# Five attention weight chunks scaled by VectorE shuffles and GpSimd multiplies, with the first loads joined and halved

## The chip, the cores and the metric

The kernel runs on the eight cores of one Trainium2 chip, one batch element to a core, with no exchange between cores. The metric is the device time in microseconds (us) of the slowest core. KB is 1024 bytes.

## The reference

One decoder layer on x of 128 tokens by 256 columns per core: attention with block-scaled weights, a recurrent mixing with a second input, and a mixture of eight small experts.

```
def _mxfp4_matmul(x, codes, scales, block_size=32):
    w = codes * jnp.repeat(scales, block_size, axis=0)
    return x @ w
...
q = _mxfp4_matmul(x, wq_codes, wq_scales) + bq      # 256 -> 16 heads of 128; k, v alike
attn = jax.nn.softmax(einsum('bqhd,bkhd->bhqk', q, k) / sqrt(128))
out = einsum('bhqk,bkhd->bqhd', attn, v)
return _mxfp4_matmul(out, wo_codes, wo_scales) + bo
...
x = x + attention(layernorm(x))
x = x + wkv(time_decay, time_first, layernorm(x), ctx)     # k = layernorm(x), v = ctx, scan over tokens
x = x + ffn(layernorm(x))   # expert: silu(x @ W1) * (x @ Wg) @ W2; one shared, top 3 of 7 routed
```

All is float32. Each row of scales belongs to 32 rows of a weight matrix, so each chunk of weights has to be multiplied by scales that are repeated over 32 partitions.

## The kernel before

**Chunks.** The weights come as 28 chunks of 128x1024 (512 KB), sixteen for the attention and twelve for the experts. `LOADS` gives the attention's order: chunks 0 to 4 are Q, K, V of head group 0 and Q, K of group 1; then for each later group its V, the output weights O of the group before, and Q, K of the group after; so (1,V) is chunk 5, (0,O) 6, (2,Q) 7, (2,K) 8, (2,V) 9, (1,O) 10, (3,Q) 11, (3,K) 12, (3,V) 13, (2,O) 14 and (3,O) 15. Chunk i goes to the buffer `w_st[i % 14]`. SyncE (SP) issues all DMAs in program order. A chunk from the fifteenth on waits until its buffer is free.

**Scaling a chunk.** The scales lie in two tables, `sc0` and `sc1`, each made of a rounded part and the rest. TensorE multiplies a table by a matrix `spread` of zeros and ones (`spread_scales`, one 128x512 matmul for each half of a chunk), which writes the scales, repeated over 32 partitions, to a PSUM bank; VectorE then multiplies the half of the chunk by that bank (`scale`, L483). A semaphore `row_mul` counts halves; TensorE waits on it before a projection and before it writes a bank again.

**The attention's loop.** `for g in range(4)`: TensorE projects Q and K of the group in float32 (`project_T`), does scores, transposes the probabilities of the group before (`probs_T`), attends (`attend`), projects the output of the group before that (`project_out`), and projects V (`project_v`). V, and all the experts' weights, are used split: ScalarE casts a chunk to a rounded part `w_s..h` (`high_part`, L355), GpSimd (POOL) subtracts it to get the rest `w_s..l` (`low_part`, L287), and `project_v` makes three passes, the last of which waits for the rest (`w_lo`). VectorE follows its own order of `queries`, `scale`, `keys`, `softmax_max`, `outputs` and `softmax_norm`.

**GpSimd's list.** After set-up, GpSimd does the low parts of (0,V), (1,V), (2,V), of two experts' chunks, of (3,V), of three more experts' chunks, and then the reciprocal square root of the second layer norm (`rstd_of(1)`, L282), for which the whole kernel waits. Its instructions run in this order, whichever is ready first.

**Warming.** TensorE does matmuls with no use ahead of the first (`WARM_START`, 8 of 128x128, L764), between the first scale matmuls and the transposes of the normalised x (`WARM_X1`, 10, L770), and later in two places (L760).

Of the kernel before, what the change touches and what calls it, by code (L numbers as in the profile page):

```python
# [7 lines left out]
ALU = mybir.AluOpType  # L8
# [23 lines left out]
TABLE = FFN // 2  # L32
# [3 lines left out]
RING = 12  # L36
# [18 lines left out]
WARM_START, WARM_X1, WARM_X2, WARM_KEYS = 8, 10, 9, 20  # L55
# [31 lines left out]
def decoder_layer(nc, x_in, ctx_in, weights, scales, consts, rows, out):  # L87
    with ExitStack() as stack:
# [13 lines left out]
        x = sb("x", [P, D])  # L102
        ctxT = sb("ctxT", [P, KT, S])
        cst = sb("cst", [P, C_ALL])
        row = sb("row", [P, R_ALL])
        ident = sb("ident", [P, P])
        spread = sb("spread", [P, P // 2, BLK], F32R)
        sc_raw = [sb(f"sc_raw{i}", [P, HALF]) for i in range(2)]
# [24 lines left out]
        y, dinv = sb("y", [P, KT, S]), sb("dinv", [P, KT, S])  # L133
# [34 lines left out]
        x_ld, ctx_ld, cst_ld, row_ld = (sem(n) for n in ("x_ld", "ctx_ld", "cst_ld", "row_ld"))  # L168
        sc_ld = [sem(f"sc_ld{i}") for i in range(2)]
# [7 lines left out]
        bc_psum, row_mul, w_hi, w_lo, bq_s = (sem(n) for n in ("bc_psum", "row_mul", "w_hi", "w_lo", "bq_s"))  # L177
# [33 lines left out]
        def loaded(eng, i):  # L211
            eng.wait_ge(w_ld[i % STAGE], 16 * (i // STAGE + 1))
# [39 lines left out]
        @block.sync  # L252
        def _(sp):
            sp.dma_start(sc_raw[0][:], scales[0]).then_inc(sc_ld[0], 16)
            sp.dma_start(x[:], x_in).then_inc(x_ld, 16)
            for i in range(FFN + NFFN):
# [7 lines left out]
                if i == 0:  # L264
                    sp.dma_start(cst[:], consts).then_inc(cst_ld, 16)
                elif i == 2:
                    sp.dma_start(sc_raw[1][:], scales[1]).then_inc(sc_ld[1], 16)
                elif i == 4:
                    sp.dma_start(row[:], rows.broadcast_to([P, R_ALL])).then_inc(row_ld, 16)
# [8 lines left out]
        def _(pool):  # L278
# [13 lines left out]

            pool.memset(ident[:], 0.0).then_inc(pool_cst, 1)
# [19 lines left out]
            pool.wait_ge(cst_ld, 16)  # L313
# [8 lines left out]
            pool.wait_ge(row_ld, 16)  # L322
# [24 lines left out]
        def _(act):  # L347
            def high_part(i):
                if i < NG:
                    scaled(act, i, V)  # L350
                else:
                    loaded(act, FFN + i - NG)
                if i >= RING:
                    act.wait_ge(v_psum, i - RING + 1)
                act.copy(parts_of(i)[0][:], whole(i)[:]).then_inc(w_hi, 1)  # L355
# [28 lines left out]
            act.wait_ge(sc_ld[0], 16)  # L384
# [5 lines left out]
            act.wait_ge(cst_ld, 16)  # L390
# [4 lines left out]
            act.wait_ge(sc_ld[1], 16)  # L395
# [55 lines left out]
        def _(dve):  # L451
# [79 lines left out]
            dve.wait_ge(x_ld, 16)  # L531
            layernorm(0, x[:], lambda: None, low_scales)
# [5 lines left out]
            dve.wait_ge(cst_ld, 16)  # L538
# [120 lines left out]
        def _(pe):  # L659
# [23 lines left out]
            def spread_scales(g, m):  # L683
                c, n = load_of(g, m), P // BLK
                if c > 2:
# [6 lines left out]
                    scaled(pe, *LOADS[last])  # L692
# [85 lines left out]
            for g in range(NG):  # L778
# [14 lines left out]
                if g < NG - 1:  # L793
# [145 lines left out]
```

## Time and profile before

| | us |
|---|---|
| median of 3 runs (range) | 91.29 (90.01 to 93.08) |
| the profiled execution, its own time | 91.07 |
| its span on the slowest core, core 2 | 89.0 |
| spans of the eight cores | 87.4 to 89.0 |
| TensorE busy on core 2 | 82.2 (92%) |
| GpSimd busy on core 2 | 48.0 (54%) |
| VectorE busy on core 2 | 57.5 (65%) |

The span runs from a core's first to its last instruction; the time is 2.07 us more than the slowest core's span, which is what lies around it. Busy shares are averages over stages: up to about 57 us the kernel is in the attention, then in the recurrent part, and from 66 us in the experts. Times in the views below are us from the start of a core's span. Core 5 is shown beside core 2, since the two are the slowest and differ in how they start.

### The profile page before, as it was taken

What the parts mean: (1) busy time and instruction counts of PE and PEld (TensorE: products, weight loads), DVE (VectorE), ACT (ScalarE), POOL (GpSimd) and SP (SyncE); (2) the same over time, 40 slices, a digit from 0 to 9 for tenths busy, and PEclk for the clock granted to TensorE, in tenths of its full rate; (3) what the DMA queues carried; (4) which work ended last, traced back from release to release, by engine and by line L of the source; (5) the groups of instructions that cost most, each with busy time, mean ns of one, the idle gap of its engine ahead of it and who ended that gap; (6) DMA issues with size and microseconds to landing.
All of it is one profiled execution on the core that took longest, in us unless ns stands there. A gap on an engine that the chain in (4) does not pass through costs nothing.

```text
span 89.0 us, 1465 instructions; the slowest of 8 cores (87.4 to 89.0 us)
## 1 busy us (share of the span) xinstructions
PE 82.2 (92%) x501; PEld 72.6 (82%) x501; DVE 57.5 (65%) x126; ACT 38.7 (43%) x91; POOL 48.0 (54%) x42
## 2 busy tenths in 40 slices
PE   2979999999789999999999989999999989999980
PEld 2959999899669999989989849868888677988970
DVE  2164359868969868597882943449926899537540
ACT  6020043335433607048987649529512833432500
POOL 4017930892081003700999999429987999980000
PEclk9999999999999999999999999999999999999999
DMA  2779999999999999999950599300000000000001
GB/s 23 227 154 283 299 325 356 320 315 360 325 346 346 343 330 296 317 291 298 309 225 22 122 291 387 151 0 0 0 0 0 0 0 0 0 7 0 0 0 59
DMA packets 5046, 15.85 MB, mean 178 GB/s; under 512 B 688, under 2 KB 1200, under 8 KB 5040
## 3 DMA queue, kind: packets, MB, share of 16 engines
q1 hardware_dynamic: 5040, 15.77, 55.8%
q8 instruction: 4, 0.07, 0.3%
q14 instruction: 2, 0.02, 0.1%
HBM read 15.64 MB, written 0.13 MB: 177 GB/s over the span
## 4 chain that ended last, share of the span: by engine, by line
PE 74%; DVE 14%; DMA 4%; issue 3%; ACT 1%; POOL 1%; DVEq 0%; ACTq 0%
PE q_ps L709 8%; PE bc_ps L696 7%; PE w_ps L752 7%; PE w_ps L673 6%; PE k_ps L709 6%; PE bc_ps L760 5%; PE v_ps L673 5%; PE w_ps L770 4%; DMA sc_raw<-scales 4%; DVE w_st L483 4%; PE t_ps L742 4%; PE s_ps L726 4%; PE q_ps L673 3%; PE bc_ps L673 3%; PE k_ps L673 2%
## 5 line engine op out<-in xcount | busy, mean ns | idle before, releaser
L483 DVE TENSOR_TENSOR w_st<-w_st,bc_ps 128x512 f32<-128x512 f32 x26 | 16.6, 680 | 2.9 <-PE bc_ps L696 1.8
L696 PE MATMUL bc_ps<-sc,spread 128*128 128x512 f32 x26 | 9.8, 458 | 1.5 <-DVE w_st L483 0.9
L287 POOL TENSOR_TENSOR w_s2l<-w_st,w_s2h 128x1024 fp32r<-128x1024 f32 x2 | 4.8, 2388 | 7.8 <-ACT w_s2h L355 7.8
L366 ACT ACTIVATE s_ps<-s_ps,nmx 128x128 f32<-128x128 f32 x14 | 4.7, 339 | 9.5 <-DVE nmx L501 8.5
L709 PEld LDWEIGHTS q_ps<-xnf,w_st 128*128 128x128 f32 x64 | 7.8, 191 | 0.3
L752 PE MATMUL w_ps<-w_st,oT 128*128 128x256 f32 x32 | 7.9, 379 | 0.0
L709 PEld LDWEIGHTS k_ps<-xnf,w_st 128*128 128x128 f32 x64 | 7.7, 192 | 0.3
L709 PE MATMUL k_ps<-xnf,w_st 128*128 128x128 f32 x64 | 7.8, 275 | 0.0
L709 PE MATMUL q_ps<-xnf,w_st 128*128 128x128 f32 x64 | 7.8, 275 | 0.0
L760 PE MATMUL bc_ps<-sc,spread 128*128 128x512 f32 x29 | 7.2, 400 | 0.0
L287 POOL TENSOR_TENSOR w_s1l<-w_st,w_s1h 128x1024 fp32r<-128x1024 f32 x2 | 4.8, 2383 | 4.2 <-ACT w_s1h L355 4.2
L287 POOL TENSOR_TENSOR w_s0l<-w_st,w_s0h 128x1024 fp32r<-128x1024 f32 x2 | 4.8, 2394 | 3.2 <-ACT w_s0h L355 3.2
L760 PEld LDWEIGHTS bc_ps<-sc,spread 128*128 128x128 f32 x29 | 5.4, 188 | 1.1
L752 PEld LDWEIGHTS w_ps<-w_st,oT 128*128 128x128 f32 x32 | 5.7, 190 | 0.6
L696 PEld LDWEIGHTS bc_ps<-sc,spread 128*128 128x128 f32 x26 | 4.2, 200 | 2.2 <-issue 2.1
L764 PE MATMUL bc_ps<-ident 128*128 128x128 f32 x16 | 3.8, 431 | 1.7 <-POOL ident L297 1.7
L282 POOL TENSOR_TENSOR rstd<-veps,mhalf 128x1 f32<-128x1 f32 x3 | 1.7, 558 | 6.8 <-DVE veps L461 6.8
L287 POOL TENSOR_TENSOR w_s4l<-w_st,w_s4h 128x1024 fp32r<-128x1024 f32 x1 | 2.4, 2376 | 5.2 <-ACT w_s4h L355 5.2
L764 PEld LDWEIGHTS bc_ps<-ident 128*128 128x128 f32 x16 | 3.5, 330 | 1.7 <-POOL ident L297 1.7
L287 POOL TENSOR_TENSOR w_s3l<-w_st,w_s3h 128x1024 fp32r<-128x1024 f32 x2 | 4.8, 2384 | 0.0
L770 PEld LDWEIGHTS w_ps<-ident 128*128 128x128 f32 x20 | 4.2, 310 | 0.2
L770 PE MATMUL w_ps<-ident 128*128 128x128 f32 x20 | 4.0, 390 | 0.0
(259 smaller groups left out, 202.4 us busy)
## 6 DMA issues: line engine op xcount, KB each, us to landing
w_st<-weights SPq DMA_DIRECT2D x28, 512.0 KB, 13.3
sc_raw<-scales SPq DMA_DIRECT2D x2, 256.0 KB, 6.7
row<-rows SPq DMA_DIRECT2D x1, 135.0 KB, 12.5
x<-x_in SPq DMA_DIRECT2D x1, 128.0 KB, 3.5
ctxT<-ctx_in SPq DMA_DIRECT2D x1, 128.0 KB, 16.8
out<-x SPq DMA_DIRECT2D x1, 128.0 KB, 1.7
cst<-consts SPq DMA_DIRECT2D x1, 33.0 KB, 6.4
```

The costliest lines, as they stand in the source:

```text
L287: pool.tensor_tensor(lo[:], whole(i)[:], hi[:].bitcast(F32), ALU.subtract).then_inc(w_lo, 1)
L366: a = act.activation(at, at, ACT.Exp, bias=nmx[:, i:i + 1], accum_out=rsum[:, i:i + 1])
L483: dve.tensor_tensor(half, half, spread_banks(c)[k][:], mult).then_inc(row_mul, 1)
L673: mm = pe.matmul(out_, l[a], r[b], start=start and n == i == 0, stop=stop and n == len(passes) - 1 and i == len(pairs) - 1)
L696: pe.matmul(spread_banks(c)[k][:], lhs, sc[c // TABLE][:], start=True, stop=True).then_inc(bc_psum, 1)
L709: mm = pe.matmul(ps[:, i * S:(i + 1) * S], w[:, at:at + DH], xnf[:, kt], start=kt == 0, stop=kt == KT - 1)
L726: mm = pe.matmul(scores_at(g, i), qT[:, i], kT[:, i], start=True, stop=True)
L742: mm = pe.matmul(o[:, i - some.start], v_sb[g % 2][:, i], pT[:, i], start=True, stop=True)
L752: mm = pe.matmul(w_ps[:, 0:D], oT[g % 2][:, i], w[:, at[i]:at[i] + D], start=False, stop=g == NG - 1 and i == GH - 1)
L760: pe.matmul(bc_ps[1][:], lhs, sc[0][:], start=True, stop=True)
L764: pe.matmul(bc_ps[1][:, 0:P], ident[:], ident[:], start=True, stop=True)
L770: pe.matmul(w_ps[:, 0:P], ident[:], ident[:], start=True, stop=True)
```

## The change

Five of the sixteen attention chunks, `SHUFFLED = [(1,O), (3,Q), (3,K), (2,O), (3,O)]`, no longer use TensorE for their scales. Their scale rows are loaded as `rows_in` (128x512); VectorE copies one row of each block of 32 partitions over the block (`shuffle`, two 128x512 stream shuffles a chunk, into one of two buffers `over`), and GpSimd multiplies the whole 128x1024 chunk in place. GpSimd waits for `shuffled`, VectorE for `pool_mul` before it writes an `over` buffer again. The loads of x and of the first table are one DMA (`first`, 128x768, 384 KB); the second table, the constants and the bias rows, which were 128 repeats of one row in DRAM, are one DMA (`second`, 128x848, 424 KB) ahead of chunk 2; chunks 0 and 1 come in halves with a semaphore each; `rows_in` (256 KB) is loaded after chunk 3. `WARM_START` goes from 8 to 11 and `WARM_X1` from 10 to 2. `RING`, the number of split buffers, goes from 12 to 11. The scaling of (0,O) moves to the banks `s_ps` and `w_ps`, and the matmul that puts x into `w_ps` moves from group 1 to group 2.

```diff
+SHUFFLED = [(1, O), (3, Q), (3, K), (2, O), (3, O)]
+SPREADS = [l for l in LOADS if l not in SHUFFLED]
-RING = 12
+RING = 11
-WARM_START, WARM_X1, WARM_X2, WARM_KEYS = 8, 10, 9, 20
+WARM_START, WARM_X1, WARM_X2, WARM_KEYS = 11, 2, 9, 20
...
         @block.gpsimd
+            def scale(g, m):
+                n, w = SHUFFLED.index((g, m)), stage(load_of(g, m))
+                loaded(pool, load_of(g, m))
+                pool.wait_ge(shuffled, 2 * (n + 1))
+                pool.tensor_tensor(w[:], w[:], over[n % 2][:], ALU.mult).then_inc(pool_mul, 1)
...
             low_part(1)
+            scale(1, O)
+            scale(3, Q)
+            scale(3, K)
             low_part(2)
+            scale(2, O)
+            scale(3, O)
             low_parts(0, LOW_V3)
...
         @block.vector
+            def shuffle(g, m):
+                n = SHUFFLED.index((g, m))
+                need(dve, pool_mul, n - 1)
+                for k in range(2):
+                    dve.stream_shuffle(over[n % 2][:, k * HALF:(k + 1) * HALF], rows_in[:],
+                                       [2 * n + k] * BLK).then_inc(shuffled, 1)
...
         def spread_banks(c):
-            return {1: (s_ps, w_ps), 2: (v_ps, t_ps), 4: (w_ps, t_ps)}.get(c, tuple(bc_ps))
+            return {1: (s_ps, w_ps), 2: (v_ps, t_ps), 4: (w_ps, t_ps), 6: (s_ps, w_ps)}.get(c, tuple(bc_ps))
...
         def scores(g):
                 need(pe, p_norm, g)
+                if g == 1:
+                    scaled(pe, 0, O)
```

SyncE's queue from the start, before: `sc_raw` are the raw tables, `cst` the constants, `row` the bias rows.

```order
L254 DMA sc_raw0<-scales 128x512
L255 DMA x<-x_in 128x256
L263 DMA w_st0<-weights 128x1024
L265 DMA cst<-consts 128x66
L263 DMA w_st1<-weights 128x1024
L263 DMA w_st2<-weights 128x1024
L267 DMA sc_raw1<-scales 128x512
L263 DMA w_st3<-weights 128x1024
L263 DMA w_st4<-weights 128x1024
L269 DMA row<-rows 128x270
L263 DMA w_st5<-weights 128x1024
```

The same queue of the changed kernel:

```order
L268 DMA first<-first_in 128x768
L272 DMA w_st0<-weights 128x512 x2
L272 DMA w_st1<-weights 128x512 x2
L273 DMA second<-second_in 128x848
L281 DMA w_st2<-weights 128x1024
L281 DMA w_st3<-weights 128x1024
L283 DMA rows_in<-rows_dram 128x512
L281 DMA w_st4<-weights 128x1024
L281 DMA w_st5<-weights 128x1024
```

The second table and the bias rows now stand ahead of chunk 2 (`w_st2`), and the shuffled scales ahead of chunk 4.

VectorE from the scaling of (2,K) in group 1 to the keys of group 2, before: `rinv` and `probs` are the softmax norm of group 1, `qT` the queries.

```order
L483 TENSOR_TENSOR w_st8<-w_st8,bc_ps0 128x512
L483 TENSOR_TENSOR w_st8<-w_st8,bc_ps1 128x512
L511 RECIPROCAL rinv<-rsum 128x4
L517 TENSOR_TENSOR probs<-s_ps,rinv 128x512
L489 SCALAR_TENSOR_TENSOR qT<-q_ps,bq 128x512
L483 TENSOR_TENSOR w_st9<-w_st9,bc_ps0 128x512
L483 TENSOR_TENSOR w_st9<-w_st9,bc_ps1 128x512
L495 TENSOR_TENSOR kT<-k_ps,cst 128x512
```

The same stretch of the changed kernel:

```order
L511 TENSOR_TENSOR w_st8<-w_st8,bc_ps0 128x512
L511 TENSOR_TENSOR w_st8<-w_st8,bc_ps1 128x512
L517 STREAM_SHUFFLE over1<-rows_in 128x512 x2
L546 RECIPROCAL rinv<-rsum 128x4
L552 TENSOR_TENSOR probs<-s_ps,rinv 128x512
L524 SCALAR_TENSOR_TENSOR qT<-q_ps,bq 128x512
L511 TENSOR_TENSOR w_st9<-w_st9,bc_ps0 128x512
L511 TENSOR_TENSOR w_st9<-w_st9,bc_ps1 128x512
L517 STREAM_SHUFFLE over0<-rows_in 128x512 x2
L530 TENSOR_TENSOR kT<-k_ps,second 128x512
```

The two shuffles for (3,Q) stand ahead of the norm of group 1, and those for (3,K) ahead of the keys of group 2; those for (1,O) stand in the same way ahead of the norm of group 0, and those for (2,O) and (3,O) on the two sides of the norm of group 2.

GpSimd from the low part of (1,V) to that of (3,V), before:

```order
L287 TENSOR_TENSOR w_s1l<-w_st5,w_s1h 128x1024
L287 TENSOR_TENSOR w_s2l<-w_st9,w_s2h 128x1024
L287 TENSOR_TENSOR w_s4l<-w_st2,w_s4h 128x1024
L287 TENSOR_TENSOR w_s5l<-w_st3,w_s5h 128x1024
L287 TENSOR_TENSOR w_s3l<-w_st13,w_s3h 128x1024
```

The same stretch of the changed kernel:

```order
L301 TENSOR_TENSOR w_s1l<-w_st5,w_s1h 128x1024
L311 TENSOR_TENSOR w_st10<-w_st10,over0 128x1024
L311 TENSOR_TENSOR w_st11<-w_st11,over1 128x1024
L311 TENSOR_TENSOR w_st12<-w_st12,over0 128x1024
L301 TENSOR_TENSOR w_s2l<-w_st9,w_s2h 128x1024
L311 TENSOR_TENSOR w_st0<-w_st0,over1 128x1024
L311 TENSOR_TENSOR w_st1<-w_st1,over0 128x1024
L301 TENSOR_TENSOR w_s4l<-w_st2,w_s4h 128x1024
L301 TENSOR_TENSOR w_s5l<-w_st3,w_s5h 128x1024
L301 TENSOR_TENSOR w_s3l<-w_st13,w_s3h 128x1024
```

Five multiplies stand between the low parts; in both kernels the low parts of three more chunks (`w_s6l`, `w_s7l`, `w_s8l`) and then `rstd` follow.

## Rows read from the trace of the kernel before

**Rows 1.** The page: span, and busy time of each engine.

```profile
span 89.0 us, 1465 instructions; the slowest of 8 cores (87.4 to 89.0 us)
PE 82.2 (92%) x501; PEld 72.6 (82%) x501; DVE 57.5 (65%) x126; ACT 38.7 (43%) x91; POOL 48.0 (54%) x42
```

**Rows 2.** Span and granted clock of two of the cores.

```profile
core 2: 89.0 us, clock 1.000
...
core 5: 88.7 us, clock 1.000
```

**Rows 3.** Timeline of TensorE, the second warming: core 2, then core 5.

```profile
7.06 4.02 PE L770 MATMUL w_ps<-ident 128*128 128x128 f32 x20
6.59 2.39 PE L770 MATMUL w_ps<-ident 128*128 128x128 f32 x20
```

**Rows 4.** Timeline of VectorE on core 5: start us, us, instruction, idle time before it.

```profile
11.86 0.69 DVE L483 TENSOR_TENSOR w_st<-w_st,s_ps 128x512 f32<-128x512 f32 x1 [1.46 <-DMA w_st<-weights]
...
13.63 0.69 DVE L483 TENSOR_TENSOR w_st<-w_st,v_ps 128x512 f32<-128x512 f32 x1 [0.49 <-DMA w_st<-weights]
14.23 0.68 DVE L483 TENSOR_TENSOR w_st<-w_st,t_ps 128x512 f32<-128x512 f32 x1
...
20.44 0.18 DVE L511 RECIPROCAL rinv<-rsum 128x4 f32<-128x4 f32 x1 [0.38 <-ACT s_ps L366]
20.65 0.69 DVE L517 TENSOR_TENSOR probs<-s_ps,rinv 128x512 f32<-128x512 f32 x1
21.26 0.68 DVE L489 SCALAR_TENSOR_TENSOR qT<-q_ps,bq 128x512 f32<-128x512 f32 x1
...
27.87 0.69 DVE L526 TENSOR_TENSOR oT<-t_ps,cst 128x512 f32<-128x512 f32 x1
28.48 1.27 DVE L483 TENSOR_TENSOR w_st<-w_st,bc_ps 128x512 f32<-128x512 f32 x2
```

**Rows 5.** Core 5, the DMAs of the second table and of chunk 3: issue, landing.

```profile
L267 SPq DMA_DIRECT2D sc_raw<-scales x1: 429/429/429, 3.6 to 3.6; - x1
...
DMA to landing us min/median/max: 10.7/10.7/10.7
L263 SPq DMA_DIRECT2D w_st<-weights x1: 1183/1183/1183, 4.0 to 4.0; - x1
...
DMA to landing us min/median/max: 11.5/11.5/11.5
```

**Rows 6.** Timeline of GpSimd on core 5, from the low part of (1,V).

```profile
24.35 2.37 POOL L287 TENSOR_TENSOR w_s1l<-w_st,w_s1h 128x1024 fp32r<-128x1024 f32 x1 [3.77 <-ACT w_s1h L355]
34.55 2.37 POOL L287 TENSOR_TENSOR w_s2l<-w_st,w_s2h 128x1024 fp32r<-128x1024 f32 x1 [7.83 <-ACT w_s2h L355]
42.15 2.39 POOL L287 TENSOR_TENSOR w_s4l<-w_st,w_s4h 128x1024 fp32r<-128x1024 f32 x1 [5.23 <-ACT w_s4h L355]
...
53.81 2.38 POOL L287 TENSOR_TENSOR w_s8l<-w_st,w_s8h 128x1024 fp32r<-128x1024 f32 x1
57.42 0.57 POOL L282 TENSOR_TENSOR rstd<-veps,mhalf 128x1 f32<-128x1 f32 x1 [1.23 <-DVE veps L461]
```

**Rows 7.** Timeline of TensorE on core 5, the last pass of the last V projection.

```profile
50.24 0.62 PE L673 MATMUL v_ps<-w_s3l,xnTh 128*128 128x512 f32 x2
```

**Rows 8.** Groups on core 2: scale matmuls; a multiply and an addition of GpSimd.

```profile
L696 PE MATMUL bc_ps<-sc,spread 128*128 128x512 f32 x26 | 9.8, 458 | 1.5 <-DVE w_st L483 0.9
L340 POOL TENSOR_TENSOR own_ev<-own_e,ctxT 128x256 f32<-128x256 f32 x1 | 0.7, 749 | 0.0
L323 POOL TENSOR_TENSOR x<-x,row 128x256 f32<-128x256 f32 x1 | 0.7, 729 | 0.0
```

**Rows 9.** Timeline of VectorE, core 1: an operation from memory to memory, and the next.

```profile
6.72 0.41 DVE L465 TENSOR_SCALAR lnx<-x,mv,rstd 128x256 f32<-128x256 f32 x1 [0.67 <-POOL rstd L282]
7.05 1.28 DVE L483 TENSOR_TENSOR w_st<-w_st,bc_ps 128x512 f32<-128x512 f32 x2
```

**Rows 10.** Timeline of VectorE on core 0, the scaling of chunk 2.

```profile
11.93 0.69 DVE L483 TENSOR_TENSOR w_st<-w_st,v_ps 128x512 f32<-128x512 f32 x1
```

More of the change, by code:

```diff
@@ L84, in down_load, with decoder_layer @@
     return DOWN_AT[e // 2]
-def decoder_layer(nc, x_in, ctx_in, weights, scales, consts, rows, out):
+def decoder_layer(nc, first_in, second_in, rows_dram, ctx_in, weights, out):
     with ExitStack() as stack:
@@ L100, in tiles @@
             return t.rearrange("p (k c) -> p k c", k=KT)
-        x = sb("x", [P, D])
+        first = sb("first", [P, D + HALF])
+        second = sb("second", [P, HALF + C_ALL + R_ALL])
+        rows_in = sb("rows_in", [P, HALF])
+        over = [sb(f"over{i}", [P, CHUNK]) for i in range(2)]
+        x, sc_raw = first[:, 0:D], [first[:, D:], second[:, 0:HALF]]
+        cst, row = second[:, HALF:HALF + C_ALL], second[:, HALF + C_ALL:]
         ctxT = sb("ctxT", [P, KT, S])
-        cst = sb("cst", [P, C_ALL])
-        row = sb("row", [P, R_ALL])
         ident = sb("ident", [P, P])
         spread = sb("spread", [P, P // 2, BLK], F32R)
-        sc_raw = [sb(f"sc_raw{i}", [P, HALF]) for i in range(2)]
         sc = [sb(f"sc{i}", [P, HALF], F32R) for i in range(2)]
@@ L253, in _ @@
         def _(sp):
-            sp.dma_start(sc_raw[0][:], scales[0]).then_inc(sc_ld[0], 16)
-            sp.dma_start(x[:], x_in).then_inc(x_ld, 16)
-            for i in range(FFN + NFFN):
+            sp.dma_start(first[:], first_in).then_inc(first_ld, 16)
+            for i in range(HALVED):
+                for k in range(2):
+                    at = slice(k * HALF, (k + 1) * HALF)
+                    sp.dma_start(stage(i)[:, at], weights[i][:, at]).then_inc(half_ld[i][k], 16)
+            sp.dma_start(second[:], second_in).then_inc(second_ld, 16)
+            for i in range(HALVED, FFN + NFFN):
                 last = i - STAGE
@@ L263, in _ @@
                 sp.dma_start(stage(i)[:], weights[i]).then_inc(w_ld[i % STAGE], 16)
[L264 to L269, printed above, removed]
+                if i == load_of(1, Q):
+                    sp.dma_start(rows_in[:], rows_dram).then_inc(rows_ld, 16)
                 elif i == load_of(2, V):
@@ L537, in _ @@
             scale(0, V)
-            dve.wait_ge(cst_ld, 16)
+            dve.wait_ge(second_ld, 16)
             dve.wait_ge(bq_s, 1)
@@ L545, in _ @@
                     scale(g, V)
+                if g == 2:
+                    shuffle(3, K)
                 keys(g)
-                if g:
-                    scale(g - 1, O)
-                if g < NG - 1:
+                if g == 1:
+                    scale(0, O)
+                if g < 2:
                     scale(g + 1, Q)
@@ L553, in _ @@
                     outputs(g - 1)
-                if g < NG - 1:
+                if g < 2:
                     scale(g + 1, K)
-                else:
-                    scale(g, O)
+                if g == 0:
+                    dve.wait_ge(rows_ld, 16)
+                    shuffle(1, O)
+                elif g == 1:
+                    shuffle(3, Q)
+                elif g == 2:
+                    shuffle(2, O)
                 softmax_norm(g)
+                if g == 2:
+                    shuffle(3, O)
             softmax_norm(NG)
@@ L935 @@
     out = nc.dram_tensor("out", (S, D), mb.dt.from_np(a["x"].dtype), kind="ExternalOutput").ap()
-    decoder_layer(nc, t["x_in"], t["ctx_in"], t["weights"], t["scales"], t["consts"], t["rows"], out)
+    decoder_layer(nc, t["first_in"], t["second_in"], t["rows_dram"], t["ctx_in"], t["weights"], out)
     r = run_bass_kernel_spmd(nc, arrays, core_ids=list(range(NB)))
```

75 lines of the change are left out of this document (44 added, 31 removed).

## The prediction

> **What bounds the kernel now.** I read the page first, then the cores, then the timelines engine by engine. The page says TensorE: it is busy for 92% of the span [rows 1]. That share invites the reading that any matmul taken out is time gained, so I looked for what TensorE waits on, and at which moment each core's chain starts.
>
> At the start there are two covers for TensorE. On core 2 the second warming ran from 7.06 for 4.02 us, on core 5 from 6.59 for only 2.39 us, for the same 20 passes [rows 3]. The granted clock reads 1.000 for both cores [rows 2], but the passes of core 2 took about the time of the lower level, 1.2 GHz, for most of that stretch; warming held TensorE there until 11.1 us. On core 5 it is the loads: VectorE waited for chunk 1 until 11.86 and for chunk 2 until 13.63 [rows 4]. Core 2 with its late clock and core 5 with its late loads are the two slowest cores, 89.0 and 88.7 us [rows 2].
>
> Call **s** the end of the scaling of chunk 2, (0,V). On core 5 it is 14.23 + 0.68 = 14.91 [rows 4]. VectorE does it ahead of the queries of group 0, so all that follows hangs on s. From s to the end of core 5's span are 88.7 - 14.9 = 73.8 us. I work on core 5, because the loads alone set its s.
>
> **The matmuls that go.** Ten scale matmuls leave TensorE (five chunks, two halves each). The 26 on `bc_ps` are busy for 9.8 us, 0.38 each [rows 8], but busy spans overlap; they follow each other at about half of their 0.46 mean, 0.23 us, so some 2.3 us of TensorE's path are freed, plus the places where a bank had to be waited for. All of it lies in groups 2 and 3. TensorE would come to the last pass of the last V projection at about 49.0 where it came at 50.24 [rows 7], if nothing else held it. The question is what comes last there instead.
>
> **The loads.** Ahead of and with chunk 2 the queue moved 256 + 128 + 512 + 33 + 512 + 512 = 1953 KB; now it is 384 + 3 x 512 + 424 = 2344 KB, 391 KB more. Nothing waits for the second table that early; chunk 2 is waited for. On core 5 the second table landed at 3.6 + 10.7 = 14.3 with 2209 KB, and chunk 3 at 4.0 + 11.5 = 15.5 with 2721 KB [rows 5]. At 2344 KB that gives 14.3 + 1.2 x 135/512 = 14.6, and s = 14.6 + 1.28 = 15.9: 1.0 us later. The lower bound is no delay at all (the 128 repeats of one short row are gone from the queue): s stays 14.9. The upper bound is 391 KB at the pace of chunks 1 to 2 on this core, 512 KB in 1.8 us: 1.4 us. I take 15.9. Halving chunks 0 and 1 lets VectorE begin their first halves earlier, about 0.6 us for each; it still waits for chunk 2 afterwards, so that is worth nothing. The eight fewer warming matmuls take 1.8 us (at 0.11 a pass) to 3.1 us (at 0.19) off TensorE's start, and that is covered too: TensorE would be through K of group 0 at 13.1 to 13.9 us and then wait for s. On a core like 2 this does remove a late start and leaves what the loads say. With the three additional matmuls at the front the late clock should disturb no core any more.
>
> **VectorE, from s to the shuffles that GpSimd needs.** From s to the norm of group 0 went 20.44 - 14.91 = 5.5 us, 0.38 of it waiting for ScalarE [rows 4]. The two shuffles for (1,O) now stand ahead of that norm. No row shows a shuffle. The nearest is VectorE's 128x512 multiply, started every 0.60 us (13.63 to 14.23), and I take that: it is the same shape. The lower bound is an operation from memory to memory, 128x256 in 0.33 us from start to start [rows 9], or some 0.46 for 128x512; the upper bound, if it took two passes over the data, 1.2. So the pair costs 1.2 less the 0.38: the norm of group 0 starts at s + 6.35. From there I find no wait left on VectorE: 19 operations of 0.60 (queries, two for (1,V), keys, two for (0,O), two for (2,Q), maximum, outputs, two for (2,K), two shuffles for (3,Q), queries, two for (2,V), two shuffles for (3,K)) are 11.4, and two norms of 20.44 to 21.26 = 0.82 are 1.64, together 13.0. What had been slack in group 1 is filled by shuffles, and TensorE's scores of group 1, which now also wait for (0,O) to be scaled, gain little. The scales for (3,K) are ready at s + 19.4, with s = 15.9 at 35.3 us.
>
> "VectorE: DVE Perf Modes" of the Trainium skill, in its perf-mode tier table, has a stream shuffle of 2048 float32 columns at about 2400 ns in its only mode; for 512 that is an estimate of 0.60, and with it the sum stays as it is. No run here shows one yet.
>
> **GpSimd.** A low part of 128x1024 starts every (53.81 - 42.15)/5 = 2.33 us when nothing is waited for [rows 6]. A multiply costs as much as an addition or subtraction: 749 and 729 ns for 128x256 [rows 8]. Five of them are 11.7 us. GpSimd had room on paper: it sat idle 7.83 us ahead of the low part of (2,V) and 5.23 ahead of the next [rows 6]. But the new multiplies can't use it all. (1,O) and (3,Q) fit in; (3,K) can't start ahead of s + 19.4. Behind it stand in GpSimd's own order, without a pause but 0.3 us for the shuffle of (2,O): (3,K), the low part of (2,V), (2,O), (3,O), the low parts of two experts' chunks, of (3,V) and of three more chunks, and then `rstd`. That is 10 x 2.33 + 0.3 = 23.6, so `rstd` starts at s + 43.0. It started at 57.42 - 14.91 = s + 42.5 before. The low part of (3,V), the seventh of the ten, ends at s + 36.0; the pass that needs it started at s + 35.3 [rows 7]. TensorE, which is there 2 us before that now, waits. Behind this pass it has 5.2 us of output projections, transposes and attention left, plus 0.9 for the statistics: s + 42.6, so GpSimd's three low parts for the experts end last by a little. This is the cost of the scaling that is moved: the queue behind the multiplies holds both the last V projection and the layer norm.
>
> After `rstd` nothing changes: 88.7 - 57.4 = 31.3 us. `RING` of 11 reuses buffers that were read long before, and the last of them waits for a projection that ScalarE waits for anyway; the price if that were wrong is one cast of 1.05 us that is not on the path. The later landings of the chunks that GpSimd multiplies are covered by its idle 2 us ahead of (3,Q) and (3,K).
>
> **The sum.** Span = s + 43.0 + 31.3 = s + 74.3, against s + 73.8 before: 0.5 lost in the attention and 1.0 lost at the start. With s = 15.9 it is 90.2; around the span lie 91.07 - 89.0 = 2.07 us, so 92.3 us. The profiled execution of before, 91.07, is 0.2 under the median of 91.29, so this is 1.0 to 1.2 us more. The forecast's own range is 91.2 (no delay of the loads) to 93.5 (the upper bound of the loads and of the small waits).
>
> **Rivals.** (1) *Faster: the loads are not late and shuffles are cheap.* The repeated row is gone and every core's chunk 2 is there as early as on core 0, which scaled it without waiting from 11.93 [rows 10], so s = 13.2 and the span 13.2 + 74.3 = 87.5; six shuffles at 0.46 take 0.8 more off the path to (3,K): 86.7, or 88.8 us. For it: core 0's loads show that the queue can be quicker than on core 5, and core 2's late clock can't return. Against it: the bytes ahead of chunk 2, which the queue moves in order. (2) *Slower: a shuffle costs more than a multiply of its shape.* Six of them lie on the path from s to (3,K). Each 0.1 us more is 0.6 in the end; at two passes it is 6 x 0.6 = 3.6 and 95.9 us. From 0.73 us a shuffle it is slower than 93.1. Nothing in the trace excludes it. (3) *Slower: GpSimd and VectorE stand in each other's way in memory.* VectorE's multiplies took one operand from PSUM; the shuffles read and write the memory that GpSimd works in. If GpSimd stood still during the two pairs behind (3,K), that would be 2.4 us and 94.7. The low parts, all between 2.34 and 2.41 us, ran beside VectorE's work of the old kind only and can't tell. "GPSIMD Engine Reference" of the Trainium skill, under Key points, has contention with VectorE instructions that run in a two-port mode or have two inputs in that memory; a shuffle has one, so by that rule this rival's price is 0 and the time 92.3; no run here shows it yet. (4) *The change does nothing at all for the end*: 91.1, within the forecast's range.
>
> **How the numbers follow.** Forecast with its range, (4) among it: 0.50. Rival (1): 0.23. Rival (2): 0.17. Rival (3): 0.10. About 2% is what a measurement of this kernel can tell from no change: faster is under 89.5, slower over 93.1. Rival (1) lies just under that bound, and I count 0.18 of it below and the rest within. Of the forecast 0.07 lies above 93.1, and of the two slower rivals all but 0.02. So faster 0.18, same 0.50, slower 0.32. A range that takes in rival (1) but for its lower half and rival (3), and leaves out most of rival (2)'s upper end, reaches from 88.8 to 95.3 and leaves out no more than 0.2.
>
> **What the profile after would show.** Right: VectorE waits for chunk 2 until about 14.6 on the slowest core; shuffles start every 0.60; GpSimd has no idle time from (3,K) to `rstd`; TensorE waits for `w_s3l` ahead of the last V projection's last pass, about 2 us; `rstd` starts about 43 us after s. Wrong: s under 14 on all cores; GpSimd idle ahead of `rstd`; shuffles over 0.7 us; low parts or multiplies of well over 2.4 us beside shuffles. If TensorE did not wait for `w_s3l`, the freed 2.3 us would show in full, and the forecast would be wrong in its main step.

## The result, and the profile after

The changed kernel takes 94.14 us (median of 7 runs, 93.02 to 94.98) where the kernel before takes 91.28 (7 runs, 90.01 to 93.08). The ratio is 1.0335, with a 95% interval of 1.0282 to 1.0387: slower by about 3%. The forecast was 92.3 us, slower by 1.1%. In several comparisons below, the cores of one die held a granted clock of about 0.81 for parts of the attention, whichever kernel ran; where a paragraph speaks of cores 0 to 3 alone, that is why.

The page of the profiled execution (94.26 us) answers to [rows 1]; the last line is TensorE's granted clock in 40 slices, in tenths.

```profile
span 92.5 us, 1439 instructions; the slowest of 8 cores (90.3 to 92.5 us)
...
PE 79.9 (86%) x481; PEld 68.9 (75%) x481; DVE 57.9 (63%) x136; ACT 38.6 (42%) x91; POOL 59.9 (65%) x47
...
PEclk9999997599999999999999858999999999999999
```

TensorE has 2.3 us less to do and the span is 3.5 us longer. The new thing is the last line: the clock has two dips. The cores, against [rows 2], where the two slowest read 1.000:

```profile
core 0: 90.3 us, clock 0.981
...
core 5: 92.5 us, clock 0.963
```

VectorE on core 5, against [rows 4] (start, us, instruction, idle time before it):

```profile
13.76 0.69 DVE L511 TENSOR_TENSOR w_st<-w_st,v_ps 128x512 f32<-128x512 f32 x1 [3.76 <-DMA w_st<-weights]
14.37 0.68 DVE L511 TENSOR_TENSOR w_st<-w_st,t_ps 128x512 f32<-128x512 f32 x1
...
21.19 0.73 DVE L517 STREAM_SHUFFLE over<-rows_in 128x512 f32<-128x512 f32 x1
...
21.82 0.74 DVE L517 STREAM_SHUFFLE over<-rows_in 128x512 f32<-128x512 f32 x1
22.46 0.16 DVE L546 RECIPROCAL rinv<-rsum 128x4 f32<-128x4 f32 x1
```

The scaling of chunk 2 ends at s = 14.37 + 0.68 = 15.05, where [rows 4] give 14.91. Shuffles follow each other every 0.63 us. The norm of group 0 starts at s + 7.4.

GpSimd on core 5, against [rows 6]: the multiply of (3,K), the low part of (3,V), the last low part, `rstd`.

```profile
36.35 2.35 POOL L311 TENSOR_TENSOR w_st<-w_st,over 128x1024 f32<-128x1024 f32 x1 [1.51 <-DVE over L517]
...
50.87 2.34 POOL L301 TENSOR_TENSOR w_s3l<-w_st,w_s3h 128x1024 fp32r<-128x1024 f32 x1
...
57.79 2.37 POOL L301 TENSOR_TENSOR w_s8l<-w_st,w_s8h 128x1024 fp32r<-128x1024 f32 x1
61.23 0.57 POOL L296 TENSOR_TENSOR rstd<-veps,mhalf 128x1 f32<-128x1 f32 x1 [1.07 <-DVE veps L486]
```

TensorE on core 5: the wait for chunk 2's banks, and the last pass of the last V projection, against [rows 7].

```profile
15.19 0.77 PE L740 MATMUL w_ps<-sc,spread 128*128 128x512 f32 x1 [2.62 <-DVE w_st L511]
...
53.26 1.22 PE L717 MATMUL v_ps<-w_s3l,xnTh 128*128 128x512 f32 x2 [2.53 <-POOL w_s3l L301]
```

The wait for `w_s3l` was foretold. The duration was not: the same two matmuls took 0.62 us in [rows 7] and 1.22 now. The windows of the same core say why; PEclk is the third column from the end.

```profile
core 5: us, PE busy (x) PEld busy (x) DVE busy (x) ACT busy (x) POOL busy (x), PEclk, DMA share, GB/s
...
14.00:16.00 2.00, 0.81 (x2) 0.50 (x2) 2.00 (x4) 0.92 (x1) 0.00 (x0) 0.78 1.03 344
16.00:18.00 2.00, 2.00 (x5) 1.49 (x5) 1.44 (x3) 0.65 (x2) 1.79 (x1) 0.50 0.97 309
...
52.00:54.00 2.00, 0.74 (x2) 0.65 (x3) 0.00 (x0) 0.00 (x0) 2.00 (x2) 0.67 1.06 410
54.00:56.00 2.00, 2.00 (x8) 1.50 (x6) 0.13 (x1) 0.79 (x2) 2.00 (x2) 0.50 0.82 260
```

Behind each of the two waits the clock is at 0.50, the lower level of 1.2 GHz. `rstd` therefore waits 1.07 us for TensorE's end of the attention, and not for GpSimd's list.

Over the seven executions, 56 core spans, the sizes separate by the mean clock of a core: 15 spans at 1.00, mean 89.4 us; 34 at 0.98, mean 90.7; 7 at 0.96, mean 92.3. The two executions in which no core is under 0.97 are the two shortest, 93.02 and 93.45. The time is that of the slowest of eight cores, so it needs only one core with two falls.

### The profile page after: what moved, and what is told of

It is laid out like the page before. It is cut to its first block, busy times and chain, and to the rows that moved or that the text cites. A ratio compares the mean times of both kernels' runs of the same rounds, so it can differ in the third digit from the quotient of the medians.

```text
span 92.5 us, 1439 instructions; the slowest of 8 cores (90.3 to 92.5 us)
## 1 busy us (share of the span) xinstructions
PE 79.9 (86%) x481; PEld 68.9 (75%) x481; DVE 57.9 (63%) x136; ACT 38.6 (42%) x91; POOL 59.9 (65%) x47
## 4 chain that ended last, share of the span: by engine, by line
PE 49%; DVE 16%; POOL 13%; DMA 11%; issue 5%; SPq 3%; ACT 0%; DVEq 0%; ACTq 0%; POOLq 0%
DMA w_st<-weights 11%; PE w_ps L798 6%; PE w_ps L717 6%; PE bc_ps L806 5%; PE v_ps L717 5%; POOL w_st L311 5%; DVE w_st L511 4%; PE s_ps L772 3%; PE q_ps L717 3%; PE bc_ps L717 3%; DVE over L517 3%; POOL w_s5l L301 3%; POOL w_s4l L301 3%; POOL w_s3l L301 2%; PE t_ps L788 2%
## 5 line engine op out<-in xcount | busy, mean ns | idle before, releaser
L311 POOL TENSOR_TENSOR w_st<-w_st,over 128x1024 f32<-128x1024 f32 x5 | 11.9, 2378 | 3.4 <-DVE over L517 3.4
L511 DVE TENSOR_TENSOR w_st<-w_st,bc_ps 128x512 f32<-128x512 f32 x14 | 9.0, 680 | 0.3 <-DMA w_st<-weights 0.3
L798 PE MATMUL w_ps<-w_st,oT 128*128 128x256 f32 x32 | 8.6, 405 | 0.0
L806 PE MATMUL bc_ps<-sc,spread 128*128 128x512 f32 x29 | 7.2, 401 | 0.0
L517 DVE STREAM_SHUFFLE over<-rows_in 128x512 f32<-128x512 f32 x10 | 6.9, 741 | 0.0
L806 PEld LDWEIGHTS bc_ps<-sc,spread 128*128 128x128 f32 x29 | 5.4, 188 | 1.1
L296 POOL TENSOR_TENSOR rstd<-veps,mhalf 128x1 f32<-128x1 f32 x3 | 2.2, 723 | 5.3 <-DVE veps L486 5.3
L740 PE MATMUL bc_ps<-sc,spread 128*128 128x512 f32 x14 | 5.0, 434 | 0.5 <-DVE w_st L511 0.5
L772 PEld LDWEIGHTS s_ps<-kT,qT 128*128 128x128 f32 x28 | 4.1, 208 | 1.8 <-issue 1.5
L772 PE MATMUL s_ps<-kT,qT 128*128 128x128 f32 x28 | 4.1, 289 | 1.1 <-DVE w_st L511 1.1
L301 POOL TENSOR_TENSOR w_s4l<-w_st,w_s4h 128x1024 fp32r<-128x1024 f32 x2 | 4.7, 2374 | 0.0
```

The costliest lines, as they stand in the source:

```text
L301: pool.tensor_tensor(lo[:], whole(i)[:], hi[:].bitcast(F32), ALU.subtract).then_inc(w_lo, 1)
L311: pool.tensor_tensor(w[:], w[:], over[n % 2][:], ALU.mult).then_inc(pool_mul, 1)
L517: dve.stream_shuffle(over[n % 2][:, k * HALF:(k + 1) * HALF], rows_in[:], [2 * n + k] * BLK).then_inc(shuffled, 1)
L740: pe.matmul(spread_banks(c)[k][:], lhs, sc[c // TABLE][:], start=True, stop=True).then_inc(bc_psum, 1)
L772: mm = pe.matmul(scores_at(g, i), qT[:, i], kT[:, i], start=True, stop=True)
L798: mm = pe.matmul(w_ps[:, 0:D], oT[g % 2][:, i], w[:, at[i]:at[i] + D], start=False, stop=g == NG - 1 and i == GH - 1)
```

## Experiments

The theory after the result: (A) the moved scaling makes TensorE wait 2.5 us for `w_s3l`, behind a GpSimd list that is about 1.1 us later than forecast (`w_s3l` ends at s + 37.1 on core 0, not s + 36.0), and (B) in that wait, and on some cores in the wait for chunk 2, TensorE's clock falls, and the work behind the wait is then on the path at half speed. Rivals: the time is GpSimd's queue alone and the clock is covered; or the moved scaling costs in itself.

### Does the clock cost anything?

**e1_warm.** Ten matmuls of no use where TensorE waits for `w_s3l`.

```diff
-                project_v(g)
+                project_v(g, lambda n: n == 1 and g == NG - 1 and keep_warm(10))
```

> The changed kernel with ten matmuls of no use put between the second and the third pass of the last V projection, where TensorE waits 2.5 us for the low part of (3,V). Theory A (GpSimd's queue holds TensorE, and the idle time lets its clock fall): the clock stays at 1.00 from 48 to 58 us, the last pass still starts with the low part, at about 51.0 on the quicker cores, and rstd starts about 1.0 us earlier than without (58.0 instead of 59.0, then bounded by GpSimd's last low part), 1.0 us off the time. Theory B (only GpSimd's queue counts, the clock is a side effect): no change within 0.3 us, since the low part of the last expert chunk ahead of rstd ends at 58.0 anyway. Theory C (VectorE is the bound): no change.

Measured: 93.09 us (92.5 to 94.35) beside 91.72 for before, 1.5% more (no interval), where the changed kernel is 3.35% above. TensorE on core 0 of this kernel, and GpSimd:

```profile
48.10 2.48 PE L806 MATMUL bc_ps<-sc,spread 128*128 128x512 f32 x10
50.84 0.74 PE L717 MATMUL v_ps<-w_s3l,xnTh 128*128 128x512 f32 x2 [0.26 <-POOL w_s3l L301]
```

```profile
55.35 2.41 POOL L301 TENSOR_TENSOR w_s8l<-w_st,w_s8h 128x1024 fp32r<-128x1024 f32 x1
57.69 0.60 POOL L296 TENSOR_TENSOR rstd<-veps,mhalf 128x1 f32<-128x1 f32 x1
```

The pass starts when it did, and `rstd` now follows GpSimd's list without idle time: at 57.69, where core 0 of the changed kernel has 59.01. Filling a wait that is no shorter is worth 1.0 to 1.3 us on a core. It doesn't reach the median in full, since the early fall stays (core 3).

**e12_warm2.** As e1_warm, and six matmuls where TensorE waits for chunk 2.

```diff
+                if g == 0:
+                    keep_warm(6)
                 if g < 2:
                     spread_scales(g + 1, Q)
```

> The changed kernel with six matmuls of no use behind the keys of group 0, where TensorE waits for chunk 2, and ten ahead of the last pass of the last V projection, where it waits for the low part of (3,V); no wait gets shorter, TensorE only does something in it. Theory (the loss beyond the forecast is TensorE's clock, which falls after both waits): granted clock 1.00 up to 60 us on cores whose die is not held lower by something else, rstd at s + 44.0 without idle time on GpSimd, spans s + 75.3, that is 89 to 90.5, a time of 91.0 to 92.3, a ratio to before of 1.00 to 1.015 where the changed kernel has 1.0335. Rival (the later time comes from GpSimd's queue alone and the clock's fall is covered): the time stays at 93.5 to 94.2.

Measured: 93.26 us (92.46 to 94.41) beside 92.41 for before, 0.9% more (no interval). On cores 0 to 3 all 24 spans of the six executions had a clock of 0.997 or more, with a mean of 89.5 us, where before had 87.7. That is the mean of the changed kernel's 15 spans without a fall, 89.4. In absolute time the expectation was missed, because cores 4 to 7 ran part of the attention at 0.81 in both kernels; the ratio, 1.009, lies where it was expected (1.00 to 1.015), but without an interval it carries little. The cores 0 to 3 carry the argument. B is a real cost and not the only one: without any fall 1.5 to 1.8 us a core remain (89.5 against 87.7 here; 89.4 against 87.9, the mean of the eight cores of before's profiled execution).

**e4_loads.** Of `second`, only the constants (33 KB) stay ahead of chunk 2; the table goes behind it, the bias rows behind chunk 5, and `rows_in` a chunk later.

```diff
-            sp.dma_start(second[:], second_in).then_inc(second_ld, 16)
+            sp.dma_start(second[:, HALF:HALF + C_ALL], second_in[:, HALF:HALF + C_ALL]).then_inc(second_ld, 16)
...
+                if i == load_of(0, V):
+                    sp.dma_start(second[:, 0:HALF], second_in[:, 0:HALF]).then_inc(table_ld, 16)
+                elif i == load_of(1, V):
+                    sp.dma_start(second[:, HALF + C_ALL:], second_in[:, HALF + C_ALL:]).then_inc(bias_ld, 16)
```

> The changed kernel with the second table behind chunk 2 and the bias rows behind chunk 5, so that only 33 KB of constants stand between chunks 1 and 2, and as many bytes ahead of chunk 2 as before the change. Theory A: chunk 2 is scaled 0.5 to 1.2 us earlier on each core, VectorE's wait for it is under 1.5 us, the clock does not fall at 14 to 20 us on any core, and the time is lower by 1.0 us plus what the fall costs on the core that is slowest, 1.0 us: 1 to 2 us. Rival (loads are not on the path, GpSimd's queue is): no change.

Measured: 91.52 us (91.22 to 92.95) beside 91.72: about level with before (no interval), where the changed kernel is 3% above; that is more than the 1 to 2 us expected. s is 12.2 to 12.5 on seven cores of the profiled execution and 13.9 on one, with a mean of 12.5 where the changed kernel has 14.1. The run also gives the best comparison for B, since two cores of one execution have the same wait and only one has a fall. Core 0, its timeline and a window:

```profile
49.43 0.73 PE L723 MATMUL v_ps<-w_s3l,xnTh 128*128 128x512 f32 x2 [2.48 <-POOL w_s3l L306]
...
56.30 0.60 POOL L301 TENSOR_TENSOR rstd<-veps,mhalf 128x1 f32<-128x1 f32 x1
```

```profile
52.00:54.00 2.00, 2.00 (x14) 1.85 (x13) 0.85 (x2) 2.00 (x3) 2.00 (x2) 1.00 0.47 186
```

Core 2 of the same execution:

```profile
50.35 0.74 PE L723 MATMUL v_ps<-w_s3l,xnTh 128*128 128x512 f32 x2 [2.52 <-POOL w_s3l L306]
...
58.49 0.57 POOL L301 TENSOR_TENSOR rstd<-veps,mhalf 128x1 f32<-128x1 f32 x1 [1.22 <-DVE veps L492]
```

```profile
52.00:54.00 2.00, 2.00 (x10) 1.55 (x9) 0.42 (x1) 0.99 (x3) 2.00 (x2) 0.50 0.67 229
```

From the pass to `rstd` it is 56.30 - 49.43 = 6.87 us at full clock and 58.49 - 50.35 = 8.14 with a fall: 1.27 us. It also shows that a wait of 2.5 us does not always bring a fall (cores 0, 1 and 3 had none). Why one core falls and another doesn't is not settled by these runs. "TensorE: Matmul & The Clock Gate" of the Trainium skill, Part 1, has the clock gated down to 1.2 GHz by missing activity and released by activity, at a moment that varies from run to run. The first part agrees with the fall to 0.50 behind core 2's wait of 2.52 us, but core 0 stayed at 1.00 behind 2.48; no run here measures how the moment of the release varies.

### The queue in front of `w_s3l`

**e2_low3 and e3_low3x.** The low part of (3,V) is moved ahead of those of two experts' chunks; in e3_low3x two experts' low parts also go behind `rstd`. The first new line is e2_low3's, the second e3_low3x's.

```diff
-LOW_V3, LOW_X2, LOW_Y = 2, 5, 7
+LOW_V3, LOW_X2, LOW_Y = 0, 5, 7
+LOW_V3, LOW_X2, LOW_Y = 0, 3, 5
```

> The changed kernel with the low part of (3,V) two places earlier in GpSimd's order, ahead of the two low parts of experts' chunks. Nothing else moves. Theory A: TensorE no longer waits for it, its clock does not fall, and TensorE is through the attention at about s + 39.5, but GpSimd's queue ahead of rstd is as long as before: rstd at s + 44.0 at the latest low part, so 1.0 us off the time. Theory B (the wait for the low part alone costs): 2.5 us off. Theory C (VectorE or the loads bound everything): no change.

> As the kernel with the low part of (3,V) two places earlier, and two of the five low parts of experts' chunks that stood ahead of rstd moved behind it. Theory A: both things for which GpSimd was late are gone; rstd starts about 3 us earlier than in the changed kernel, at about 56 us on the quicker cores, and the time is 91.2 us, or 1.5 lower if the later low parts stay hidden in the experts. Theory C: no change. If the experts' stage becomes longer, TensorE waits there for the last low parts.

e2_low3 measured 94.33 us (93.83 to 97.06) beside 91.72: the expected 1.0 us did not come. TensorE doesn't wait for `w_s3l` any more, but GpSimd's list ahead of `rstd` is as long as it was, so TensorE waits there; `rstd` starts at s + 44.5 on cores 0 to 3. Core 1, TensorE and windows:

```profile
60.00 0.69 PE L724 MATMUL k_ps<-ident,lnx 128*128 128x128 f32 x2 [3.49 <-DVE lnx L490]
```

```profile
60.00:62.00 2.00, 2.00 (x8) 1.81 (x9) 0.89 (x2) 1.27 (x6) 0.51 (x1) 0.50 0.00 0
62.00:64.00 2.00, 2.00 (x7) 1.61 (x7) 1.97 (x5) 2.00 (x3) 2.00 (x3) 0.50 0.00 0
```

The wait moved by one stage, to 3.49 us, and the fall with it, into the recurrent part. This is the clearest case of a wait that only changes its place.

e3_low3x measured 90.63 us (90.25 to 92.01) beside 91.72. On core 0:

```profile
52.03 2.37 POOL L301 TENSOR_TENSOR w_s6l<-w_st,w_s6h 128x1024 fp32r<-128x1024 f32 x1
55.68 0.57 POOL L296 TENSOR_TENSOR rstd<-veps,mhalf 128x1 f32<-128x1 f32 x1 [1.28 <-DVE veps L486]
```

Two low parts fewer stand ahead of `rstd`; it starts at s + 41.2 on cores 0 to 2 and at s + 41.8 on core 3, where the changed kernel has s + 45.1 (core 0), and TensorE's longest wait left is that for chunk 2, 1.4 us. Of the 3.9 us, about 1.1 are the fall. So A holds, and it is the order of GpSimd's list, not GpSimd's total work, that makes the wait.

**e8_halfmul.** GpSimd multiplies only half the columns of the five chunks; the other half stays unscaled.

```diff
-                pool.tensor_tensor(w[:], w[:], over[n % 2][:], ALU.mult).then_inc(pool_mul, 1)
+                pool.tensor_tensor(w[:, 0:HALF], w[:, 0:HALF], over[n % 2][:, 0:HALF], ALU.mult).then_inc(pool_mul, 1)
```

> The changed kernel with GpSimd multiplying only the first half of each of the five chunks (the second half of their columns stays unscaled, so 1.2 us instead of 2.35 a chunk). The shuffles stay. Theory A (GpSimd's time behind the shuffles of (3,K) is what ends last): three of the multiplies stand ahead of the low part of (3,V) and of rstd, so the low part ends 3.3 us earlier at about s + 33.8, TensorE no longer waits for it, and rstd starts at s + 41.5: 2.5 to 3.5 us off the time. Theory C (VectorE's chain and the shuffles are the bound): under 0.5 us off.

Measured: 92.47 us (91.0 to 93.71), ratio 1.0114 (1.004 to 1.0187). Half of the multiplies' 11.9 us is gone, yet `w_s3l` ends only 1.3 us earlier (s + 35.8 on core 0, changed kernel s + 37.1) and TensorE still waits 2.25 us for it, where 3.3 us and no wait were expected, because GpSimd then waits for the shuffles, 2.59 us ahead of (3,K) and 1.61 and 0.83 ahead of the next two. The moved scaling is a chain of two engines: making one cheaper shows the other.

### The start

**e6_start.** The new start alone (joined and halved loads, `second` ahead of chunk 2, warming of 11 and 2, `RING` 11); TensorE scales all chunks.

```diff
-SHUFFLED = [(1, O), (3, Q), (3, K), (2, O), (3, O)]
+SHUFFLED = []
```

> The kernel before with the change's start alone: joined and halved first loads, the second table and the bias rows ahead of chunk 2, warming of 11 and 2; no shuffles, no multiplies on GpSimd (the shuffled scale rows are not loaded), 11 split buffers. Theory A: chunk 2 is as late as in the changed kernel, s is 13.7 to 14.5, TensorE idles ahead of it, and the span is s + 74, with 1.0 more where the clock falls: 0.5 to 1 us slower than before. Rival (the shuffles and GpSimd's queue are the whole loss): as before or faster by the warming saved.

Measured: 91.79 us (91.56 to 92.04), ratio 1.0141 (1.0066 to 1.0217). Six cores have spans of s + 73.8 as before; cores 1 and 3 had a fall at 14 to 20 us and the longest spans, 89.1 and 89.4. The start costs 1.4% alone. How that divides into falls and bytes is not shown: in two of the four executions (92.04 and 91.60 us) the slowest core had no such fall but a clock of 0.99.

**e7_warm.** The changed kernel with the warming of before.

```diff
-WARM_START, WARM_X1, WARM_X2, WARM_KEYS = 11, 2, 9, 20
+WARM_START, WARM_X1, WARM_X2, WARM_KEYS = 8, 10, 9, 20
```

> The changed kernel with the warming of before (8 and 10 matmuls instead of 11 and 2). Theory A (the warming is covered by the wait for chunk 2): s as in the changed kernel; TensorE is busy 0.9 to 2 us longer ahead of chunk 2 and idles less, so that the clock falls at 14 to 18 us on fewer cores; time the same or up to 0.5 us less. Rival (less warming is a gain of its own): 1 us slower.

Measured: 93.46 us (92.31 to 95.73), ratio 1.0221 (1.0105 to 1.0337). No core of the profiled execution falls at 14 to 20 us, but the interval overlaps that of the changed kernel, and the 18 spans without any fall have a mean of 89.7 us (88.7 to 90.9), where the changed kernel has 89.4. No gain or loss by the warming can be told from this. Core 6, with 93.9 us the longest span, fell at another place: its clock is 0.50 from 28 to 30 us, behind waits of 0.72 and 1.09 us, the second for the scaling of (0,O). Every core of the changed kernel has this second wait too, and there it brought no fall on core 0.

### What the moved scaling is worth with the waits gone

**e5_combo and e9_combo** are one kernel: the changed one with the loads of e4_loads and the order of e3_low3x. e5_combo's profiled execution was disturbed as a whole (269.15 us), so that it has no profile to read; its other three took 88.2 to 88.5 us, beside 90.81.

> The second table and the bias rows moved behind chunk 2 and chunk 5, together with the low part of (3,V) two places earlier and two experts' low parts behind rstd. Theory A (three separate costs: late chunk 2, GpSimd's queue ahead of the third pass, GpSimd's queue ahead of rstd, each with a fall of the clock): s at 12.3 as with the loads alone, rstd at s + 41.2 as with the queue alone, 31.3 behind it: span 84.8 to 86 us, time 87 to 88.5. Rival (the two share one cost, since GpSimd's chain starts from s): no better than the queue's order alone, 90.6 us.

> The changed kernel with the loads of e4_loads (constants alone ahead of chunk 2) and GpSimd's order of e3_low3x together, timed again for an undisturbed profile. Theory (the loss is one late load plus GpSimd's queue, each with a fall of TensorE's clock behind the wait that it makes): both waits are gone, so s is about 12.5, rstd starts at s + 41.5, the granted clock is 1.00 on nearly every core, spans are 12.5 + 41.5 + 31.3 = 85.3 on cores with early loads and up to 87 on the others, the time 88 to 88.5, some 2.5 us under before. Rival (the shuffles themselves cost something that neither wait shows): 90 or more.

e9_combo measured 88.06 us (87.7 to 88.75), ratio 0.9734 (0.9657 to 0.9811): faster than before, where the changed kernel is slower by 3%. Core 5, VectorE at chunk 2, then GpSimd:

```profile
11.10 0.69 DVE L517 TENSOR_TENSOR w_st<-w_st,v_ps 128x512 f32<-128x512 f32 x1 [0.66 <-DMA w_st<-weights]
...
53.61 0.57 POOL L301 TENSOR_TENSOR rstd<-veps,mhalf 128x1 f32<-128x1 f32 x1 [1.27 <-DVE veps L492]
```

s is 12.39, `rstd` starts at s + 41.2, and after it come 31.4 us, as before.

**e10_loads_ts and e11_loads_order** do the same without shuffles: the start with e4_loads' loads, and then, in e11_loads_order alone, also e3_low3x's order.

```diff
-SHUFFLED = [(1, O), (3, Q), (3, K), (2, O), (3, O)]
+SHUFFLED = []
...
-LOW_V3, LOW_X2, LOW_Y = 2, 5, 7
+LOW_V3, LOW_X2, LOW_Y = 0, 3, 5
```

> Only the new start with the loads of e4_loads; TensorE scales all sixteen chunks as in before. s is 12.3 to 12.7 where before has 13.2 to 14.9, and from s on nothing differs from before (s + 73.8): spans of 86.3 to 87.5, a time of 88.5 to 89.5, 1.5 to 2.5 us under before. If that holds, most of the gain of e9_combo is the loads'. Rival: later loads (table, bias rows) come late for GpSimd or ScalarE, or freed TensorE time meets nothing, and the time is before's, 91.

> As e10_loads_ts, with the low part of (3,V) two places earlier and the others' as in e3_low3x: e9_combo and this one differ by the scaling alone. Theory: without shuffles TensorE, not GpSimd, sets the last V projection, so the order is worth nothing and the time is that of e10_loads_ts; e9_combo is 1.0 to 1.5 us faster than this, which is what the ten scale matmuls are worth once no wait stands in their place (2.3 us by the prediction's count, less what VectorE's and GpSimd's chains take back). Rival: e9_combo and this are the same within 0.5 us, and the moved scaling is worth nothing even then.

Measured: 89.48 us (89.07 to 89.82), ratio 0.9873 (0.9812 to 0.9934), and 89.04 us (88.76 to 89.28), ratio 0.9826 (0.977 to 0.9883). So the new start with these loads is 1.3% faster than before, where the same start with the table ahead of chunk 2 (e6_start) was 1.4% slower, and the order adds little where TensorE sets the pace. e9_combo is 0.98 us faster than e11_loads_order; the two intervals overlap, but each of its eight times (87.70 to 88.75) lies under each of the six there (88.76 to 89.28). On core 5 `rstd` starts at s + 41.2 against s + 42.5. The ten scale matmuls, counted as 2.3 us, are thus worth 1.0 to 1.3. The two shuffles ahead of the norm of group 0 put it at s + 6.3 where e11_loads_order has s + 5.5; that this 0.8 is the rest was not tested.

## Why the prediction was wrong, point by point

**The mechanism was mostly right.** Chunk 2 is waited for; shuffles and multiplies queue; GpSimd runs without a gap behind (3,K) but for one (0.51 us, a shuffle of (2,O), counted as 0.3); TensorE waits for `w_s3l` (2.53 us, "about 2 us"); nothing changes behind `rstd` (31.3 us, both on paper and on core 5). Freed TensorE time did not show. The time lies above the forecast's own range of 91.2 to 93.5 and within the wide one of 88.8 to 95.3 that takes in the rivals, and "same" was the likeliest outcome forecast where "slower" was measured.

**The step that failed** is the price of what stands behind the wait: "Behind this pass it has 5.2 us of output projections, transposes and attention left, plus 0.9 for the statistics: s + 42.6, so GpSimd's three low parts for the experts end last by a little." That is [rows 7]'s work at [rows 7]'s clock. From the end of `w_s3l` to `rstd` I counted 7.0 us; core 5 took 61.23 - 53.21 = 8.02, with GpSimd idle for the last 1.07. On TensorE's branch alone, up to the end of `veps`, I counted 6.6 us; it took 7.9 on core 5, and 6.8 on core 0 of e4_loads, whose clock stayed up. The amount of work was counted about right, its clock was not. I had put an idle time of 2 us into TensorE's stream and went on to price its matmuls as if it had been busy. Filling the wait (e1_warm, e12_warm2) gives the 1.0 to 1.3 us back, and two cores of e4_loads differ by 1.27.

**The same miss at the start.** "With the three additional matmuls at the front the late clock should disturb no core any more." I thought of the clock as something that has to be reached once. On core 5 it was reached, and lost again in the 2.62 us of idle time ahead of 15.19: the norm of group 0 starts at s + 7.4 where I had s + 6.35; core 0, which waited 0.54 us there, has s + 6.3. [Rows 3] had the price in plain sight: the same 20 passes in 4.02 us or in 2.39.

**The loads.** I put s at 15.9 on core 5; it is 15.05. Over eight cores the mean of s went from 13.8 to 14.1. The 1.0 us was too much; the queue carried 2344 KB almost as early as the 1953 before. But e4_loads and e10_loads_ts show what lay beside the question that I asked: with the table behind chunk 2, the mean of s over the eight cores of one execution each is 12.5 and 12.4. Against the changed kernel these 1.6 us are the edit of e4_loads. Against before, 1.4 us are left that the bytes don't explain, since before has the table behind chunk 2 too and the same 1953 KB ahead; they come from the rest of the new start. The "worth nothing" of the prediction for the halved chunks may be wrong with it: the halves, the joined first load and the fewer warming matmuls were not tested apart.

**VectorE's way to (3,K).** Six shuffles at 0.60 became 0.63, and with small waits the scales are ready at s + 20.1 on core 0, not s + 19.4. From there to the end of `w_s3l` it is 17.0 us, not 16.6. "VectorE: DVE Perf Modes" of the Trainium skill, in its perf-mode tier table, gave an estimate of 0.60 for a shuffle, from its figure for 2048 columns; the 0.63 between starts agrees within 5%.

**The sum on core 5.** Span = s + 74.3 was forecast, s + 77.45 was measured. The 3.15 us: 1.05 the early fall, 0.85 the chain to (3,K)'s multiply, 0.26 from there to `w_s3l`, 1.02 the late fall. With s 0.85 lower than forecast and 0.3 less around the span, that is 92.3 + 3.15 - 0.85 - 0.3 = 94.3. Two thirds of the 3.15 us are the clock.

**The rivals.** (1) failed: chunk 2 is waited for on every core, 1.5 us or more. (2) failed: 0.63 from shuffle to shuffle, short of the 0.73 from which it decides. (3) failed: multiplies beside shuffles took 2.35 to 2.42 us. "GPSIMD Engine Reference" of the Trainium skill, under Key points, has no contention for an instruction with one input in that memory that runs outside a two-port mode; the rows agree. The time is near rival (3)'s 94.7 by accident. The mechanism that decided was none of the rivals, though [rows 3] were read and told.

## What to carry to other kernels

When a sum puts a new idle time of a couple of microseconds into TensorE's stream, price the work behind it at both clock levels, and ask whether that work is on the path; with eight cores, one that falls is enough. Work that is moved to an engine with spare time brings its gain only if that engine's list is reordered with it, so that what others wait for stands ahead of what nobody waits for (here from 3% above before to 1% below it, 94.14 and 90.63 us, by three numbers). And look at which bytes stand ahead of the first chunk that is waited for before counting anything later: moving the table behind it gave 1.6 us here.

## What was not expected of the hardware

The wait sets no fixed price. Waits of 2.5 us for `w_s3l` brought a fall on all eight cores of the changed kernel's profiled execution, and none on cores 0, 1 and 3 of e4_loads; none came on cores 2, 4 and 5 of e7_warm either. At the start, within one execution of e6_start, core 1 fell after a wait of 1.40 us and core 0 did not after one of 1.77.

A second, smaller drop comes without idle time, to several cores of one die at once. In the profiled execution of e9_combo:

```profile
core 0: 85.8 us, clock 0.983
...
core 3: 85.7 us, clock 0.985
core 4: 85.2 us, clock 0.999
```

Core 0 in windows; TensorE is busy in all of both:

```profile
46.00:48.00 2.00, 2.00 (x12) 1.64 (x12) 1.45 (x4) 1.97 (x9) 2.00 (x2) 1.00 0.85 305
50.00:52.00 2.00, 2.00 (x12) 1.76 (x11) 0.64 (x2) 2.00 (x3) 2.00 (x2) 0.81 1.14 334
```

Cores 0 to 3 ran from 48 to 54 us at 0.81 or 0.82, cores 4 to 7 at 1.00, and `rstd` starts at s + 42.0 on core 0 against s + 41.2 on core 5: 0.8 us. With the long waits gone, this is what makes the slowest core: in all eight executions of e9_combo it is one of cores 0 to 3, with a mean clock under 0.99. It does not always take the whole die. In the profiled execution of e10_loads_ts, core 0 and then core 2:

```profile
42.00:44.00 2.00, 2.00 (x13) 1.75 (x12) 1.77 (x3) 1.77 (x3) 2.00 (x1) 1.00 0.94 309
42.00:44.00 2.00, 2.00 (x11) 1.69 (x11) 1.88 (x3) 1.59 (x3) 2.00 (x1) 0.81 0.99 352
```

There cores 2 and 3 were at 0.81 from 42 to 46 us, and cores 0 and 1 of the same die at 1.00 with TensorE as busy. "TensorE: Matmul & The Clock Gate" of the Trainium skill, Part 1, has a limit on peak current that takes a die to 13/16 of the clock once three of its cores run dense matmuls; the value of 0.81 agrees with it, and so does the whole die in e9_combo. In e10_loads_ts only two of the die's four cores dropped, and there the measurement decides; no run here varied the number of cores.
